# Shared tiles of 16 rows instead of 32, packed products in two pieces, and a rearranged end of the attention loop

**Profile.** How to read it: one execution, slowest core, us unless ns; L and a number is a source line. 1 busy time by engine, 2 the same in 40 slices (tenths; PEclk the granted TensorE clock), 3 DMA queues, 4 the chain that set the end, 5 groups by cost and what they waited for, 6 DMA issues and landing times.

```text
span 403.7 us, 9351 instructions
## 1 busy us (share of the span) xinstructions
PE 381.3 (94%) x3805; PEld 236.7 (59%) x3806; DVE 245.1 (61%) x496; ACT 209.5 (52%) x397; POOL 137.2 (34%) x137
## 2 busy tenths in 40 slices
PE   8999888999999999998989999999999999999992
PEld 3465552333333333433433334999899998997991
DVE  7887979889889898589799210776133241230310
ACT  4569656877868787466667988221111111212120
POOL 7339885130403115021137212017442212413321
PEclk9999999999999999999999999999999999999997
DMA  7326014573582919612024396602632121321342
GB/s 249 109 100 98 20 39 83 80 223 104 132 264 69 319 15 317 187 47 97 2 88 149 91 414 181 201 15 85 201 67 40 29 51 28 44 43 23 37 119 26
DMA packets 22824, 45.25 MB, mean 112 GB/s; under 512 B 4464, under 2 KB 15472, under 8 KB 21936
## 3 DMA queue, kind: packets, MB, share of 16 engines
q0 software_dynamic: 9280, 30.41, 27.0%
q1 hardware_dynamic: 13116, 14.00, 13.3%
q10 hardware_dynamic: 388, 0.27, 0.2%
HBM read 23.76 MB, written 15.59 MB: 97 GB/s over the span
## 4 chain that ended last, share of the span: by engine, by line
PE 62%; DVE 21%; issue 4%; ACT 4%; DMA 4%; POOL 2%; SPq 1%; ACTq 1%; DVEq 0%; POOLq 0%
PE psum L1515 59%; DVE mem L1197 13%; ACT mem L1007 3%; POOL xg_d L781 2%; DMA mem<-x 1%; DVE mem L1142 1%; DMA mem<-xg_d 1%; PE psum L1828 1%; DMA xg_d<-mem 1%; PE psum L1676 1%; DVE mem L1245 1%; PE psum L1702 1%; PE psum L1720 1%; ACTq L981 0%; DVE mem L1152 0%
## 5 line engine op out<-in xcount | busy, mean ns | idle before, releaser
L1515 PE MATMUL psum<-mem 98*32 98x512 bf16 (+12 forms) x3673 | 368.5, 392 | 12.8 <-DVE mem L1197 6.5
L1515 PEld LDWEIGHTS psum<-mem 98*32 98x32 bf16 (+7 forms) x3673 | 223.2, 126 | 146.1 <-ACT mem L1007 35.4
L1197 DVE TENSOR_REDUCE mem<-psum 128x1 f32<-128x1024 f32 x128 | 152.1, 1218 | 27.2 <-PE psum L1515 26.8
L1007 ACT ACTIVATE mem<-psum 128x512 f32<-128x512 f32 x256 | 138.5, 610 | 46.8 <-PE psum L1515 45.4
L1032 ACT ACTIVATE mem<-psum 128x384 f32<-128x384 f32 (+3 forms) x32 | 15.1, 471 | 72.5 <-PE psum L1515 72.5
L805 POOL DMA_INDIRECT sum_d<-mem x17 | 26.7, 1570 | 68.6 <-ACT mem L1040 48.0
L753 POOL DMA_DIRECT2D mem<-gate_up x21 | 15.4, 740 | 76.2 <-DMA mem<-mem 76.2
L1384 DVE COPY mem<-mem 128x3 f32<-128x3 f32 x18 | 3.3, 185 | 54.7 <-PE psum L1828 54.7
L1397 DVE TENSOR_TENSOR mem<-mem,psum 128x384 f32<-128x384 f32 (+3 forms) x32 | 16.8, 527 | 29.9 <-ACT mem L1035 27.9
L1040 ACT ACTIVATE mem<-psum,mem 128x256 f32<-128x256 f32 x18 | 8.5, 473 | 41.0 <-PE psum L1515 41.0
L781 POOL DMA_INDIRECT xg_d<-mem x16 | 15.9, 993 | 7.3 <-issue 4.5
(11 more groups left out here) (136 smaller groups left out, 197.1 us busy)
## 6 DMA issues: line engine op xcount, KB each, us to landing
xg_d<-mem POOLq DMA_DIRECT2D x8, 1036.0 KB, 12.1
mem<-gate_up POOLq DMA_DIRECT2D x8, 688.0 KB, 5.1
mem<-gate_up POOLq DMA_DIRECT2D x8, 624.0 KB, 6.9
mem<-down POOLq DMA_DIRECT2D x4, 1024.0 KB, 9.2
mem<-mem SPq DMA_DIRECT2D x54, 64.0 KB, 2.8
mem<-mem SPq DMA_DIRECT2D x18, 128.0 KB, 4.5
mem<-xg_d SPq DMA_DIRECT2D x16, 129.5 KB, 2.2
mem<-x SPq DMA_DIRECT2D x4, 256.0 KB, 4.3
```

The lines of the kernel that those rows point to most:

```text
L1007: nc.scalar.activation(prob[:, t % 8], psum[:, score_bank(n, t)], ACT.Exp, scale=HD ** -0.5).then_inc(exp_ready, 1)
L1197: V.tensor_reduce(mx[:, par, k:k + 1], banks(2 * (k % 2), 2), AX.X, ALU.max).then_inc(max_ready, 1)
L1515: return nc.tensor.matmul(*a, **k)
```

**Old kernel.**

| what | value |
|---|---|
| median of 3 runs | 407.31 us (406.38 to 407.88) |
| profiled execution, time | 405.84 us |
| profiled execution, span | 403.7 us |
| granted TensorE clock, mean | 0.993 |
| PE busy | 381.3 us (94%) |
| DVE busy | 245.1 us (61%) |
| ACT busy | 209.5 us (52%) |
| POOL busy | 137.2 us (34%) |

**Reference program.**

```python
# attention: 16 heads of 16 columns, rotary embedding over all 256 columns of q and k
scores = jnp.einsum('bhqd,bhkd->bhqk', q, k) * scale
attn = jnp.einsum('bhqk,bhkd->bhqd', jax.nn.softmax(scores, axis=-1), v)
combined = g * mem_out + (1.0 - g) * attn      # mem_out: linear attention with elu features
out = combined @ Wo.T

# experts: 1024 tokens, E = 8 experts, F = 688, K = 2 experts for each token
logits = xf @ router_w.T
top_v, top_i = jax.lax.top_k(logits, K)
probs = softmax(top_v)
g = jnp.einsum('th,efh->etf', xf, gate_w)
u = jnp.einsum('th,efh->etf', xf, up_w)
y = jnp.einsum('etf,ehf->eth', silu(g) * u, down_w)
out = jnp.einsum('te,eth->th', combine, y)     # only the chosen experts count
```

**Patch.** UR goes from 32 to 16; a shared tile still gives each of its four experts a quarter of 32 partitions (QUAD), of which 16 are now loaded. CAP becomes 272. The lists of the experts in DRAM are 128 rows longer (LIST), and the fill of the lists grows with them. Rows of a shared tile that hold no data are sent to the padding rows by a new constant column. In all but the last 40 steps a packed product is made in two pieces of 256 columns, one step apart. In the last 40 steps an exponential covers two banks at once, every second step. There the products stay whole. Two copies go from ACT to DVE, and the first transpose of the second half and its two projections come 16 to 21 steps sooner.

```diff
--- before.py
+++ after.py
@@ -26,8 +26,10 @@
 
 
 
-UR = 32
-PER = P // UR
+UR = 16
+QUAD = 32
+PER = P // QUAD
+LIST = T + P
 CAP = 2 * P + UR
 ENDS = 3
 TILES = ([("A", e) for e in range(E - ENDS)]
@@ -44,7 +46,7 @@
 NY = 4
 MORE = (T - CAP + P - 1) // P
 NMORE = 16
-NSLOT = (E * T) + P
+NSLOT = E * LIST + P
 ROW = H + 3
 EPS = 1e-5
 NQ = NH // 4
@@ -67,7 +69,8 @@
 C_PAD = C_COUNT + NMORE
 C_TOK = C_PAD + 1
 C_LIST = C_TOK + TT
-NCONST = C_LIST + E
+C_SHARED = C_LIST + E
+NCONST = C_SHARED + 1
 
 
 def constants():
@@ -85,7 +88,8 @@
     c[:, C_COUNT:C_COUNT + NMORE] = np.arange(NMORE)
     c[:, C_PAD] = T + p
     c[:, C_TOK:C_TOK + TT] = np.arange(TT) * P + p[:, None]
-    c[:, C_LIST:C_LIST + E] = e * T
+    c[:, C_LIST:C_LIST + E] = e * LIST
+    c[:, C_SHARED] = p % QUAD < UR
     inv_freq = np.float32(1) / np.float32(10000) ** (np.arange(0, H, 2, dtype=np.float32) / np.float32(H))
     angle = inv_freq[:, None] * np.arange(T, dtype=np.float32)[None]
     turned = p.reshape(-1, 4, HD).transpose(0, 2, 1).reshape(-1)
@@ -375,8 +379,7 @@
             STEPS + 12: (0, "xn2T", 2), STEPS + 13: (0, "copy", 2), STEPS + 14: (0, "xn2T", 3),
             STEPS + 15: (0, "copy", 3), STEPS + 17: (0, "logits", 0),
             STEPS + 27: (0, "rank", 0),
-            3 * STEPS + 13: (1, "combT", 0), 3 * STEPS + 15: (1, "copy", 0),
-            3 * STEPS + 19: (1, "wo", 0), 3 * STEPS + 23: (1, "wo", 1)}.items()}
+            3 * STEPS - 3: (1, "combT", 0), 3 * STEPS + 2: (1, "wo", 0), 3 * STEPS + 6: (1, "wo", 1)}.items()}
 
 
         SIDE = {NQ * STEPS + n: w for n, w in {
@@ -575,10 +578,10 @@
                 kind, e = TILES[ROWS_IN[x]]
                 if kind == "M":
                     for j in range(PER):
-                        row = (PER * e + j) * T + 2 * P
-                        sp.dma_start(xg[UR * j:UR * j + UR, x % 2], xg_d[row:row + UR, :]).then_inc(xg_in[x % 2], 16)
+                        row = (PER * e + j) * LIST + 2 * P
+                        sp.dma_start(xg[QUAD * j:QUAD * j + UR, x % 2], xg_d[row:row + UR, :]).then_inc(xg_in[x % 2], 16)
                 else:
-                    row = e * T + (P if kind == "B" else 0)
+                    row = e * LIST + (P if kind == "B" else 0)
                     sp.dma_start(xg[:, x % 2], xg_d[row:row + P, :]).then_inc(xg_in[x % 2], 16)
 
             start_sum(0)
@@ -612,7 +615,7 @@
                 sp.wait_ge(more_again, 16 * ENDS)
                 with sp.Fori(0, NMORE) as i:
                     with sp.If_lt(sp.to_reg(i), more):
-                        row = sp.value_load(row_i[0:1, bass.ts(i, 1)], min_val=0, max_val=E * T)
+                        row = sp.value_load(row_i[0:1, bass.ts(i, 1)], min_val=0, max_val=E * LIST)
                         sp.dma_start(xg[:, 0], xg_d[bass.ds(row, P), :]).then_inc(more_in, 16)
 
                         e = sp.value_load(ex_i[0:1, bass.ts(i, 1)], min_val=0, max_val=E - 1)
@@ -765,9 +768,9 @@
             for u in range(NQ):
                 load_gate_up(u)
                 for e in FILLS[u]:
-                    fill(e * T, (e + 1) * T)
+                    fill(e * LIST, (e + 1) * LIST)
                 if u == NQ - 1:
-                    fill(E * T, NSLOT)
+                    fill(E * LIST, NSLOT)
                 pool.wait_ge(av_ps, 8 * u + 8)
                 stage_v(u + 2, u % 2, (u + 2) % NQ)
                 mix(u)
@@ -1001,18 +1004,27 @@
             def steps(i, t):
 
                 u, r, n = place(i, t)
-                if t % 4 == 0 and t >= 8:
-                    act.wait_ge(av_ps, 16 * i + t // 4 - 1)
-                act.wait_ge(sct_ps, n + 1)
-                nc.scalar.activation(prob[:, t % 8], psum[:, score_bank(n, t)], ACT.Exp,
-                                     scale=HD ** -0.5).then_inc(exp_ready, 1)
+                if isinstance(n, int) and n >= TAIL:
+                    if t % 4 == 1:
+                        act.wait_ge(av_ps, 16 * i + t // 4 - 1)
+                    if t % 2:
+                        act.wait_ge(sct_ps, n + 1)
+                        c, bk = (t - 1) % 8, score_bank(n - 1, t - 1)
+                        nc.scalar.activation(prob[:, c:c + 2], psum[:, bk:bk + 2], ACT.Exp,
+                                             scale=HD ** -0.5).then_inc(exp_ready, 2)
+                else:
+                    if t % 4 == 0 and t >= 8:
+                        act.wait_ge(av_ps, 16 * i + t // 4 - 1)
+                    act.wait_ge(sct_ps, n + 1)
+                    nc.scalar.activation(prob[:, t % 8], psum[:, score_bank(n, t)], ACT.Exp,
+                                         scale=HD ** -0.5).then_inc(exp_ready, 1)
                 if isinstance(n, int) and n < 4:
                     lin_copy(n + 2)
                 if isinstance(n, int) and n == 7:
                     act.wait_ge(res_ready[2], 1)
                     mid_part(3, slice(0, HB), resid_3).then_inc(mid_ready[2], 1)
 
-                if r == (3 if isinstance(n, int) and n >= TAIL else 1) and t > 3:
+                if r == 2 and t > 3 and not (isinstance(n, int) and n >= TAIL):
                     osb_copy(u - 1, (t // STEPS - 1) % 2)
                 if isinstance(n, int) and n in POST:
                     hf, f, k = POST[n]
@@ -1348,6 +1360,12 @@
                         mix_sums(u - 1)
                     else:
                         mix_outputs(u - 1, (u + 3) % NQ)
+                if isinstance(n, int) and n == TAIL + 6:
+                    dve.wait_ge(combT_ps, 3)
+                    V.tensor_copy(combT[:, 0], psum[:, bank(1, 0)]).then_inc(combT_ready, 1)
+                if isinstance(n, int) and n == LAST + 3:
+                    dve.wait_ge(av_ps, 8 * (UNITS - 1))
+                    V.tensor_copy(osb[:, (UNITS - 2) % 2], psum[:, 6]).then_inc(osb_ready, 1)
                 if isinstance(n, int) and n == FIRST_X + 1:
                     xgT_copy(0)
                     take_meta(0)
@@ -1389,7 +1407,7 @@
                 if kind == "B":
                     j = e % PER
                     dve.wait_ge(xgT_ready, ROWS_IN.index(TILES.index(("M", e // PER))) + 1)
-                    V.tensor_copy(xgT[:, par, :, P:], xgT_m[:, :, UR * j:UR * j + UR])
+                    V.tensor_copy(xgT[:, par, :, P:], xgT_m[:, :, QUAD * j:QUAD * j + UR])
                 turned_x(par).then_inc(xgT_ready, 1)
 
             def times(half, slot, n):
@@ -1421,7 +1439,8 @@
                 V.tensor_copy(weight_y[:, t:t + 1], m[:, 0:1])
                 if shared(t):
                     pad = const[:, C_PAD:C_PAD + 1]
-                    link(V.tensor_tensor(off[:, K:], m[:, 1:2], pad, ALU.subtract))
+                    link(V.scalar_tensor_tensor(out=off[:, K:], in0=m[:, 1:2], scalar=pad, in1=const[:, C_SHARED:C_SHARED + 1],
+                                                op0=ALU.subtract, op1=ALU.mult))
                     for k in range(K):
                         ins = V.scalar_tensor_tensor(out=off[:, k:k + 1], in0=m[:, 2:3], scalar=float(k), in1=off[:, K:],
                                                      op0=ALU.is_equal, op1=ALU.mult)
@@ -1467,7 +1486,7 @@
             link(V.tensor_tensor(cmp_j, rows.unsqueeze(2).to_broadcast([P, E, MORE]),
                                  const[:, C_J:C_J + MORE].unsqueeze(1).to_broadcast([P, E, MORE]), ALU.is_gt))
             link(V.tensor_reduce(tiles, cmp_j, AX.X, ALU.add))
-            V.tensor_scalar(delta, tiles, -1.0, float(T // P), ALU.mult, ALU.add)
+            V.tensor_scalar(delta, tiles, -1.0, float(LIST // P), ALU.mult, ALU.add)
             link(V.tensor_tensor(cmp, tiles.unsqueeze(1).to_broadcast([P, E, E]),
                                  const[:, C_LTI:C_LTI + E * E].rearrange("p (e j) -> p e j", e=E), ALU.mult))
             link(V.tensor_reduce(cum, cmp, AX.X, ALU.add))
@@ -1482,7 +1501,7 @@
             V.tensor_scalar(ex_i, ex_f, float(E - 1), None, ALU.min).then_inc(more_ready, 1)
             link(V.tensor_tensor(ex_r, ex_n, count, ALU.add))
             link(V.tensor_scalar(ex_n, ex_r, float(P), float(CAP), ALU.mult, ALU.add))
-            V.tensor_scalar(row_i, ex_n, float(E * T), None, ALU.min).then_inc(more_ready, 1)
+            V.tensor_scalar(row_i, ex_n, float(E * LIST), None, ALU.min).then_inc(more_ready, 1)
 
             take_meta(3)
             for g in range(3, len(GATED)):
@@ -1648,7 +1667,7 @@
                 strips(score_bank(n, t), lambda c: kst[0:SROWS + 2, u % NQ, j, kb * P + c:kb * P + c + 32],
                        qst[0:SROWS + 2, u % 4, j]).then_inc(sct_ps, 1)
 
-            def product(i, g):
+            def product(i, g, halves=(0, 1)):
 
                 u, kb = 2 * i + g // 8, g % 8
                 pe.wait_ge(exp_ready, 2 * STEPS * i + 4 * g + 4)
@@ -1656,10 +1675,13 @@
                     if g:
                         pe.wait_ge(osb_ready, u)
                     pe.wait_ge(v_staged, u + 1)
-                for j in range(4):
```

(19 more changed lines are left out.)

**Effect.** Faster: a run takes 1.6% less time than it did.

The changed kernel takes 400.78 us (median; 399.51 to 400.98) against 407.14 us before: ratio 0.9837, 95% interval 0.981 to 0.9865, so 6.4 us less.

A forecast was written before the change was run, and what follows sets the result against it. PE's chain with DVE's maxima was taken to set the pace in attention, and PE without idle time in the expert stage. Terms: 4.1 + 1.5 + 2.3 = 7.9 us, 407.3 to 399.4 us; range 395.0 to 404.5.

The forecast's parts named there:

- Expert stage: Shared-tile experts' gate and up matmuls: 16 fewer columns save 11 to 12 ns over 352 matmuls, about 4.1 us.
- Products in two pieces: Packed products in attention: two pieces cost about the same busy time, but shorten waits between PE and DVE, 1.5 us.
- Last 40 steps: End of attention: two-bank exponentials spare 2.4 us and moved copies 1.2 us on ACT; 2.3 of these 3.6 us counted.
- The other side: Expert stage: an expert with 273 to 288 rows needs an extra pass, giving 412.9 us; chance of slower 0.13.

**Why the prediction was right in its sum and wrong in two of its terms.**

**The main cause.** The kernel became 6.4 us faster (407.14 to 400.78 us, ratio 0.9837, interval 0.981 to 0.9865; forecast 399.4, range 395.0 to 404.5), and 4.5 us of that are there because TensorE multiplies 144 instead of 160 columns for the eight experts' second tiles, in a stage in which it hardly ever idles. With 160 columns put back on TensorE alone, and all else of the change kept, the kernel took 405.34 us and the expert stage 130.30 instead of 125.85 us. With the 16-row tiles alone it took 400.62 us and the stage 126.03 us, against 131.12 before. About 0.9 us more come from the products in pieces, and nothing from the last 40 steps of attention.

**Expert stage, forecast 4.1 us, measured 5.1 to 5.3.** The columns themselves are 4.45 us: 12.6 ns for each of 352 records, where interpolation between 160 and 128 columns gave 11 to 12. The rest of 0.8 us is mostly one wait of 0.66 us for a load of rows. It is not tied to the narrower tiles: the kernel with only its last 40 steps of attention changed has 32-row tiles and does not have the wait (stage 130.59 us), and the one with the 16 rows alone has 0.3 us of it. The Trainium skill, page TensorE: Matmul & The Clock Gate, section Back-to-back issue gap, has the spacing of matmuls that each load new weights set by both operations. The traces agree in so far as weight loads are busy 19.4 of the 20 us from 300 to 320 us before and after, and each record still became shorter with its columns. The same section's gap of an isolated matmul, N/2.4 + 2.5 ns, would give an estimate of 6.7 ns for 16 columns; the runs show 12.6 for a record of these float32 matmuls, and the measurement decides.

**Products in two pieces, forecast 1.5 us, measured about 0.9.** The kernel before, with only the packed products of attention cut into two pieces of 256 columns, took 406.03 us (ratio 0.9965, interval 0.9947 to 0.9983), and attention ended 0.92 us sooner. The direction was right, the reasons were not borne out. That two pieces cost about what one product costs was argued from a wrong count: each float32 matmul leaves two records, so four of 512 columns are 1.04 us of busy time, not 519 ns, and in two pieces 1.19 us instead of 488 ns. TensorE as a whole was hardly busier for it (119.75 us of 124.94 against 119.55 of 125.16, between GpSimd's loads of expert weights near 82 and 208 us, which stand in every trace), as busy times of its neighbouring instructions overlap. And the gain was to come from shorter waits between TensorE and VectorE. What shrank between these two marks were the waits of weight loads for exponentials, 8.7 us instead of 20.1; VectorE's waits for scores went from 18.4 to 18.7 us, and the stretch gained 0.2 us. The rest of the gain lies ahead of and behind it, and which wait it came out of stays open.

**Last 40 steps, forecast 2.3 us, measured none.** This is the step that failed. The forecast let an exponential cover two PSUM banks and moved two copies from ScalarE to VectorE, and took most of what ScalarE saves for time. The kernel before with only these steps changed took 406.76 us (ratio 0.9984, interval 0.996 to 1.0007), and from GpSimd's load near 208 us to the end of attention 41.65 against 41.64 us; with the products in pieces, this stretch takes 41.47 us in the new form and 41.43 in the old. Two things were wrong. First, an exponential over two banks was to spare 120 ns a pair, an estimate that no row stood behind. Single ones in a row started every 478 ns, a pair every 0.96 us; those over two banks started every 0.92 to 0.98 us, so at most 40 ns were spared. Of the 3.6 us that were to leave ScalarE, 1.53 did (busy 20.32 of 24 us near the end of attention instead of 21.85), most of it the two copies. Second, the freed time was taken to shorten the stretch. ScalarE waited for TensorE instead, 7.2 us of the stretch instead of 5.9. TensorE was busy 23.51 of these 24 us before, so as long as its work stayed the same, less than half a microsecond was there to be had, and the forecast had cited such a row and still counted 2.3 us.

TensorE's load is not the whole reason either. With half of the columns of the ten products in these steps left out, up to 4.4 us of its work, the stretch became 1.67 us shorter with exponentials of one bank. That is what ScalarE had waited for TensorE there and no longer did; the first 14 exponentials took 6.69 us both times. With the new form the same cut gained 1.61 us, and the stretch took 40.04 against 39.97 us, although TensorE was busy only 37.05 us of it and ScalarE 33.38. So the two engines wait for each other in the new form even when neither is full. What part of that comes from the pair of banks and what from the moved projections stays open.

**The other side.** The forecast's way to a slower kernel was an expert with more than 272 rows, which would have needed an extra pass. None is there: the trace has 36 row transposes, two for each of the 18 tiles, before and after.

**The sum.** The 2.3 us missing from the last steps and 0.6 from the pieces were partly made up by 1.0 to 1.2 us more in the expert stage, more than half of it the wait that comes and goes. So the time came within 1.4 us of the forecast although one of its three terms was absent, and that is luck in part. The parts add up: executions at a mean clock of 0.992 or more took 405.68 us before, 400.49 with the 16 rows alone (5.2 less), 404.74 with the split alone (0.9 less) and 405.85 with the last steps alone (0.2 more); the one such execution of the whole change took 399.51 us (6.2 less).

**What to carry to other kernels.**

Where one engine has no idle time, cut its operands and price the cut by the same instruction at two sizes. Where two engines pass work back and forth, what one of them saves shortens the stretch at most by the idle time of the other, as long as the other's work stays the same, so look at both before adding up. What merging two instructions saves is read from the distance between starts in a run without gaps, not from the mean duration of one. Count how many records one instruction leaves before dividing a group's busy time. Marks of the program that stand in every trace (a load, a table load, the last transpose) tell stages apart where the times of whole executions scatter by 1 or 2 us: the same attention steps agreed within 0.02 us in two kernels, the expert stage with the same program within 0.5 us.

**What the runs showed of the hardware.**

- A float32 matmul leaves two records (a transpose by TensorE leaves one), and 16 columns fewer shortened each record's share of a busy stage by 12.6 ns at a granted clock of 1.00.
- ScalarE's exponentials from PSUM started every 478 ns one bank at a time and every 0.92 to 0.98 us two banks at a time, in rows without a gap, although single ones have a mean duration of 610 ns and those over two banks of 1024.
- From 48 to 52 us TensorE was busy 2.20 of 4 us in the profiled executions of the changed kernel and of the one with the 16 rows alone. In the first the granted clock then fell towards its lower level for 4 us (0.57 from 52 to 56 us), in the second it stayed at 1.00. With the drop the marks behind it came about 1.4 us later (against the kernel before 0.2 us ahead at 48.5 us, 1.2 us behind at 62 us).
- Four float32 matmuls of 512 columns, packed into four strips of 32 columns of the array, took 1.04 us of TensorE's busy time, and four of 256 columns 0.59 us.
